# Moving the subtractions of the experts' weights from GpSimd to VectorE, and making the tiles' table in four steps

### What is the reference?

```python
x = x + _L0_gnn_ref(_layernorm(x), adj, L0_gnn_W, L0_gnn_a)
x = x + _L0_ffn_ref(_layernorm(x)[None], L0_ffn_weight, L0_ffn_bias)[0]
x = x + _L1_gnn_ref(_layernorm(x), adj, L1_gnn_W, L1_gnn_a)       # x: 4096 x 128, adj: 4096 x 4096
x = x + _L1_ffn_ref(_layernorm(x)[None], Wg, bg, bias, W1, b1, W2, b2)[0]

def _L1_ffn_ref(x, Wg, bg, bias, W1, b1, W2, b2):                 # W1: 8 x 128 x 256, W2: 8 x 256 x 128
    gate_logits = x_flat @ Wg + bg + bias
    topk_vals, topk_idx = jax.lax.top_k(gate_logits, 2)
    topk_w = jax.nn.softmax(topk_vals, axis=-1)
    combine = (jax.nn.one_hot(topk_idx, 8) * topk_w[..., None]).sum(axis=1)
    h = jax.nn.relu(jnp.einsum('td,edh->teh', x_flat, W1) + b1)
    y = jnp.einsum('teh,ehd->ted', h, W2) + b2
    return jnp.einsum('ted,te->td', y, combine)
```

### What does the change do?

VectorE takes over the subtraction of the last row (panel 4, steps 0, 2, 6 and 7) and the low parts (steps 5, 6 and 7 of the panels 5 and 6, and step 0 of the panel after each). ScalarE no longer writes the scaled weights back: it writes their f16 high parts in one operation, and VectorE scales again as it subtracts. GpSimd keeps its other work, and sends the tokens of panel 1 in one go. The table of the last panel, made behind the masks of step 6, is made in four steps behind those of the steps 2, 4, 5 and 6; its second part (`tile_ends`) stays behind the last masks.

```diff
-        def tile_table(dve, part, chain):
-            link = linker(dve, chain)
+        def tile_table(part, link):
...
+            def tiles_of_experts():
...
+            def experts_of_tiles():
...
+            def columns():
...
+            def rows():
...
+            return tiles_of_experts, experts_of_tiles, columns, rows
...
+            def less_last(dve, q):
+                n = HID * E // SUB
+                cols = slice(n * q, n * q + n)
+                dve.wait_ge(W1_loaded, 16 * 2)
+                nc.vector.tensor_tensor(flat(W1_in)[:, cols], flat(W1_in)[:, cols], flat(W1_last)[:, cols],
+                                        ALU.subtract).then_inc(W1_less, 1)
+
+            def low_of_weights(dve, k, q):
+                whole, parts = ((W1_in, W1_p), (W2_in, W2_p))[k]
+                n = HID * E // SUB
+                cols = slice(n * q, n * q + n)
+                dve.wait_ge(experts_high, SUB * k + q + 1)
+                last = nc.vector.scalar_tensor_tensor(parts[:, 1, cols], flat(whole)[:, cols], SW, parts[:, 0, cols],
+                                                      ALU.mult, ALU.subtract)
+                if q == SUB - 1:
+                    last.then_inc(weights_low, 1)
+
             def after_masks(dve, w, j):
+                if w == 4 and j in (0, 2, 6, 7):
+                    less_last(dve, (0, 2, 6, 7).index(j))
+                if w in (5, 6) and j >= 5:
+                    low_of_weights(dve, w - 5, j - 5)
+                if w in (6, 7) and j == 0:
+                    low_of_weights(dve, w - 6, SUB - 1)
+                if w == PANELS - 1 and j in (2, 4, 5, 6):
+                    table_steps[(2, 4, 5, 6).index(j)]()
...
-                elif j == 6 and w == PANELS - 1:
-                    ends.append(tile_table(dve, 0, table_chain[0]))
-                elif j == 7 and w == PANELS - 1:
-                    tile_ends(dve, 0, ends[0])
...
-                    nc.scalar.mul(flat(whole)[:, cols], flat(whole)[:, cols], SW).then_inc(experts_scaled, 1)
-                    act.wait_ge(experts_scaled, 4 * (w - 5) + q + 1)
-                    nc.scalar.copy(parts[:, 0, cols], flat(whole)[:, cols]).then_inc(experts_high, 1)
+                    nc.scalar.mul(parts[:, 0, cols], flat(whole)[:, cols], SW).then_inc(experts_high, 1)
...
-                        if w == 4:
-                            pool.wait_ge(W1_loaded, 16 * 2)
-                            for q in range(SUB):
-                                send(pool, w - 3, range(2 * q, 2 * q + 2))
-                                cols = slice(n * q, n * q + n)
-                                nc.gpsimd.tensor_tensor(flat(W1_in)[:, cols], flat(W1_in)[:, cols],
-                                                        flat(W1_last)[:, cols], ALU.subtract).then_inc(W1_less, 1)
-                        if w in (5, 6):
-                            for q in range(SUB - 1):
-                                low_of_weights(q)
                         norm_factors(pool, w - 1)
-                        if w in (5, 6):
-                            low_of_weights(SUB - 1).then_inc(weights_low, 1)
                         low_parts(nc.gpsimd, w - 1)
...
         def vector(dve, finish_last):
...
+                tile_ends(dve, 0, table_link)
                 batches = {1: (0, 2), 3: (2, 4), 6: (4, 8), 9: (8, 12), 12: (12, 18)}
                 finish_last(dve, range(0, 2))
```

More of the change, by code:

```diff
@@ L606, in per_tile @@
                 return v.rearrange("p (t o) -> p t o", o=1)
[L608 to L626, removed]
@@ L627, in tile_table @@
-            return link
+            def tiles_of_experts():
+                link(nc.vector.tensor_tensor(count_e, next_row_of[:, part], first_row[:, part], ALU.subtract))
+                link(nc.vector.tensor_tensor(more[:, :, 0:most], per_tile(count_e).to_broadcast((P, E, most)),
+                                             per_expert(iota_m[:, 0:most]).to_broadcast((P, E, most)), ALU.is_gt))
+                link(nc.vector.tensor_reduce(tiles_e, more[:, :, 0:most], AX.X, ALU.add))
+                link(nc.vector.scalar_tensor_tensor(upto, order8, 0.0, per_expert(tiles_e).to_broadcast((P, E, E)),
+                                                    ALU.is_ge, ALU.mult))
+                link(nc.vector.tensor_reduce(tiles_to, upto, AX.X, ALU.add))
@@ new lines, in experts_of_tiles @@
+            def experts_of_tiles():
+                link(nc.vector.tensor_tensor(past[:, 0:n], per_tile(iota_t[:, 0:n]).to_broadcast((P, n, E)),
+                                             per_expert(tiles_to).to_broadcast((P, n, E)), ALU.is_ge))
+                link(nc.vector.tensor_reduce(expert_f[:, cols], past[:, 0:n], AX.X, ALU.add))
+            def columns():
+                link(nc.vector.tensor_tensor(past_n[:, 0:n], past[:, 0:n], per_expert(tiles_e).to_broadcast((P, n, E)),
+                                             ALU.mult))
+                nc.vector.tensor_scalar(col_i[:, cols], expert_f[:, cols], E - 1.0, float(HID), ALU.min, ALU.mult)
+                nc.vector.tensor_scalar(hot_t[:, cols], expert_f[:, cols], expert_row, HOT, ALU.is_equal, ALU.mult)
+                nc.vector.tensor_scalar(row_f[:, cols], expert_f[:, cols], float(PART_TOKENS[part] + P),
+                                        float(PART_BASE[part]), ALU.mult, ALU.add)
@@ new lines, in rows @@
+            def rows():
+                link(nc.vector.tensor_reduce(place_f[:, cols], past_n[:, 0:n], AX.X, ALU.add))
+                link(nc.vector.tensor_tensor(place_f[:, cols], iota_t[:, 0:n], place_f[:, cols], ALU.subtract))
+                nc.vector.scalar_tensor_tensor(row_i[:, cols], place_f[:, cols], float(P), row_f[:, cols],
+                                               ALU.mult, ALU.add).then_inc(table_ready, 1)
+            return tiles_of_experts, experts_of_tiles, columns, rows
@@ L1053, in attention_stage @@
                 W2_loaded = stage_sem(L + "W2_loaded")
-                experts_scaled = stage_sem(L + "experts_scaled")
                 experts_high = stage_sem(L + "experts_high")
@@ L1058, in attention_stage @@
                 weights_low = stage_sem(L + "weights_low")
-                experts = moe_stage(acc_out, weights_low, table_chain)
+                table_link = linker(nc.vector, table_chain[0])
+                experts = moe_stage(acc_out, weights_low, table_chain, table_link)
                 gate_sum = stage_sem(L + "gate_sum")
@@ L1273, in after_masks @@
                     nc.vector.tensor_tensor(expert_row, expert_row, lane, ALU.add)
-            ends = []
+            if layer == 1:
+                table_steps = tile_table(0, table_link)
             @block.vector
@@ L1536, in _, with moe_stage @@
                         add(w - 1)
-                        if w >= 3 and w != 4:
+                        if w >= 3:
                             send(pool, w - 3)
-                        whole, parts = ((W1_in, W1_p), (W2_in, W2_p))[w == 6]
-                        n = HID * E // SUB
-                        def low_of_weights(q):
-                            cols = slice(n * q, n * q + n)
-                            pool.wait_ge(experts_high, SUB * (w - 5) + q + 1)
-                            return nc.gpsimd.tensor_tensor(parts[:, 1, cols], flat(whole)[:, cols], parts[:, 0, cols],
-                                                           ALU.subtract)
-                        if w == 4:
-                            pool.wait_ge(W1_loaded, 16 * 2)
-                            for q in range(SUB):
-                                send(pool, w - 3, range(2 * q, 2 * q + 2))
-                                cols = slice(n * q, n * q + n)
-                                nc.gpsimd.tensor_tensor(flat(W1_in)[:, cols], flat(W1_in)[:, cols],
-                                                        flat(W1_last)[:, cols], ALU.subtract).then_inc(W1_less, 1)
-                        if w in (5, 6):
-                            for q in range(SUB - 1):
-                                low_of_weights(q)
                         norm_factors(pool, w - 1)
-                        if w in (5, 6):
-                            low_of_weights(SUB - 1).then_inc(weights_low, 1)
                         low_parts(nc.gpsimd, w - 1)
                     experts.gpsimd(pool)
-        def moe_stage(acc_out, weights_low, table_chain):
+        def moe_stage(acc_out, weights_low, table_chain, table_link):
             L = "m_"
@@ L1935, in vector @@
                         place(dve, FIRST + 1)
-                        tile_ends(dve, 1, tile_table(dve, 1, table_chain[1]))
+                        link_b = linker(nc.vector, table_chain[1])
+                        for step in tile_table(1, link_b):
+                            step()
+                        tile_ends(dve, 1, link_b)
                     elif g == 5:
```

### Where does the old version spend its time?

The page is one execution under the profiler, slowest core; times in us unless marked ns, Lnnn a source line. Parts: engine busy times, 40 slices in busy tenths (PEclk is TensorE's granted clock), DMA queues, the critical chain, the costliest instruction groups (busy, mean ns, idle before and its releaser), DMA issues.

```text
span 700.9 us, 17238 instructions
## 1 busy us (share of the span) xinstructions
PE 619.0 (88%) x5932; PEld 531.5 (76%) x5932; DVE 568.1 (81%) x1424; ACT 466.4 (67%) x737; POOL 304.6 (43%) x423
## 2 busy tenths in 40 slices
PE   3648899999999999695999999989998989999980
PEld 3537788888888888694788888878787877788860
DVE  5889998898988976878987868797877887757494
ACT  2979888688777873368777575647677546665540
POOL 3721345244343310220032146566766617777771
PEclk9969999999999999897999999999999999999996
DMA  9976797998989700000060041030100216452445
GB/s 163 100 76 59 76 78 74 99 79 78 92 77 96 61 12 0 0 1 18 1 78 16 1 137 34 22 94 26 29 24 8 62 47 155 115 130 67 154 131 165
DMA packets 48946, 47.87 MB, mean 68 GB/s; under 512 B 7493, under 2 KB 42133, under 8 KB 48885
## 3 DMA queue, kind: packets, MB, share of 16 engines
q0 software_dynamic: 22464, 25.08, 31.9%
q1 hardware_dynamic: 25270, 20.44, 12.2%
q10 hardware_dynamic: 1152, 1.57, 0.8%
HBM read 84.74 MB, written 12.66 MB: 139 GB/s over the span
## 4 chain that ended last, share of the span: by engine, by line
PE 45%; issue 3%; ACT 2%; DVE 2%; DMA 1%; POOL 1%; DVEq 0%; ACTq 0%; POOLq 0%
PE PS L1314 31%; PE PS L1729 5%; PE PS L1755 5%; PE PS L1723 1%; PE PS L1698 1%; POOL ys L1671 1%; PE PS L1749 1%; PE PS L1341 1%; ACT work L254 1%; DVE X L1911 1%; DMA V<-ys 1%; ACT turned L473 0%; PE PS L492 0%; DMA ys<-work,mask 0%; PE PS L506 0%
## 5 line engine op out<-in xcount | busy, mean ns | idle before, releaser
L1314 PE MATMUL PS<-V,work 128*128 128x258 f16 x4048 | 457.6, 274 | 30.4 <-DVE work L1205 14.9
L1314 PEld LDWEIGHTS PS<-V,work 128*128 128x128 fp8e4 x4048 | 393.5, 98 | 92.8 <-issue 38.1
L254 ACT ACTIVATE work<-s_row,s_big 128x512 uint8<-128x512 f32 (+1 forms) x270 | 213.1, 862 | 77.4 <-DVE work L1200 70.9
L1200 DVE TENSOR_TENSOR work<-mask,work 128x512 uint32<-128x512 uint32 x128 | 95.2, 744 | 58.8 <-PE PS L1314 45.7
L246 DVE TENSOR_SCALAR work<-s_row,neg_s 128x512 uint8<-128x512 f32 (+1 forms) x242 | 137.9, 571 | 0.0
L210 POOL DMA_DIRECT2D raw<-in_adj x128 | 70.8, 557 | 108.0 <-DVE turned L219 90.8
L1222 DVE TENSOR_TENSOR work<-mask,work 128x512 uint32<-128x512 uint32 x126 | 93.4, 741 | 0.1
L582 POOL DMA_INDIRECT xs<-mask x56 | 62.6, 1118 | 33.5 <-DVE mask L574 16.9
L1511 POOL TENSOR_TENSOR work<-work 128x258 f32<-128x258 f32 x56 | 44.4, 803 | 71.3 <-ACT work L1359 67.9
L1359 ACT ACTIVATE work<-PS,AC 128x258 f32<-128x258 f32 x128 | 52.0, 475 | 33.9 <-PE PS L1314 30.1
L228 ACT ACTIVATE mask<-turned 128x2048 uint16 (+2 forms) x36 | 61.5, 1712 | 8.7 <-DVE turned L219 8.7
(11 more groups left out here) (214 smaller groups left out, 583.7 us busy)
## 6 DMA issues: line engine op xcount, KB each, us to landing
raw<-in_adj POOLq DMA_DIRECT2D x128, 128.0 KB, 6.3
mask<-xs SPq DMA_DIRECT2D x70, 64.5 KB, 1.9
s_row<-s_rows SPq DMA_DIRECT2D x14, 256.0 KB, 3.2
V<-ys SPq DMA_DIRECT2D x7, 512.0 KB, 5.0
X<-in_x SPq DMA_DIRECT2D x8, 256.0 KB, 5.0
mask<-in_L_ffn_W SPq DMA_DIRECT2D x2, 1024.0 KB
out_x<-X ACTq DMA_DIRECT2D x24, 64.0 KB
xs<-raw SPq DMA_DIRECT2D x2, 516.0 KB
```

Source lines behind the costliest of these rows:

```text
L254: last = nc.scalar.activation(gate8[j % 2][:, :, s], s1_row[:, w % 2, :], ACT.Relu, scale=BIG, bias=s2_big[:, SUB * j + s:SUB * j + s + 1])
L1200: nc.vector.tensor_tensor(m1, adj_w, gate8[j % 2].rearrange("p i s -> p (i s)").bitcast(U32), ALU.bitwise_and).then_inc(m1_ready, 1)
L1314: last = nc.tensor.matmul(acc(ib, m), lhs[:, s, ib * P:ib * P + P], V[m][:, SUB * j + s, :], start=(j == 0 and s == 0), stop=(j == PANELS ...
```

### How long did it take before?

| | us |
|---|---|
| median of 3 runs | 704.46 (702.91 to 705.36) |
| profiled execution: its time / its span | 702.61 / 700.9 |
| busy: PE / DVE / ACT / POOL | 619.0 / 568.1 / 466.4 / 304.6 |
| 450 to 460 us: PE / DVE / POOL busy | 9.21 / 9.09 / 8.68 |
| 460 to 470 us: PE / DVE / POOL busy | 7.91 / 9.90 / 7.63 |
| 400 to 530 us: DVE's masks waiting for PE | 16.0 + 6.1 |

### What was expected?

TensorE's mask matmuls were taken to set the pace in the second attention layer; 6.9 us of gaps less 2.4 us staying or coming anew gave a 4.5 us gain, so 700.0 us, range 697.0 to 704.5 us.

### Faster or slower?

The kernel now needs 1.3% less time.

The changed kernel took 694.83 us (694.61 to 695.38), the one before 704.18 us (702.91 to 705.36; four runs of each): a ratio of 0.9872, with a 95% interval of 0.986 to 0.9885. The profiled execution took 695.38 us for a span of 693.7 us; that is 7.2 us less than the one of before, 702.61 us.

The account below looks back on a forecast made before the run.

Parts of the forecast that it names:

- this mechanism: Panels 4 to 6, second attention layer: GpSimd's operations slow VectorE, so masks come late and TensorE stands; without them masks come sooner.
- the charge for VectorE's new work: 2.4 us of gaps stay or come anew, as VectorE's twelve operations (9 us) and table pieces mostly, not wholly, find room.
- the gaps themselves: TensorE's four breaks in the second attention layer: 2.08, 1.60, 1.59 and 1.65 us, together 6.9 us, answered for by moved work.
- The table: Last panel: TensorE's 1.65 us gap before the last step, right behind the table made in one piece, counted among the gaps.
- ScalarE's saving: A copy saved for each chunk is off the path, since VectorE's masks are not seen to wait for ScalarE.
- The way to the slower side: VectorE lacks room; half its added 9 us, less saved contention, become gaps: about 707 us; slower by over 0.3% given 0.10.

### Why the direction was right and the gain was twice the forecast

- **The main cause.** The kernel became faster because GpSimd's subtractions no longer stop VectorE's operations in the panels 4 to 6, where TensorE waits for VectorE's masks. With twelve idle subtractions put back on GpSimd at the old places, whose results nobody reads, the changed kernel took 704.92 us in place of 694.83, all of the gain and a little more; by the traces these three panels took 10.06 us more. In the trace of before one mask operation took 3.69 us beside three subtractions in a row, and 0.66 us in the same place after the change. The prediction had this mechanism, from one operation that took 1.27 us beside GpSimd and 0.55 us without.
- **What fell short: the charge for VectorE's new work.** The prediction took 2.4 us off because part of the gaps would stay or come anew. This is the step that failed. In the panels 4 to 6 nothing stayed: each takes 30.2 us, as panel 3, which had no such work, did before the change. The twelve operations measured 8.6 us in all (estimated: 9), so their price was right; but VectorE's masks still waited 12.3 us (6.4 + 5.9) for TensorE between 446 and 543 us. Only the last panel kept a gap, of 0.65 us ahead of its step 5. VectorE's room had been counted in a trace in which the collisions took part of it: in these three panels it was busy 80.8 us before the change and 79.2 us after, with the new work.
- **What was undersized: the gaps themselves.** In panel 4 the prediction counted the largest gap, 2.08 us; from mark to mark the panel lost 3.53 us (33.72 - 30.19), since gaps of 0.14 and 0.65 us and slower matmuls after each gap (3.68 us for 32 in place of 3.52) belong to it as well. Panels 5 and 6 lost 1.75 and 1.74 us, where 1.60 and 1.59 had been counted. The three together are 1.75 us above their count.
- **The table** was priced too high, with the whole gap of 1.65 us ahead of the last step of the last panel. Made in four pieces, it left 0.65 us ahead of step 5: the last panel gained 0.81 us, and with the table in one piece again the kernel took 696.12 us, 1.3 us more. That this error runs against the one on the other gaps is luck.
- **ScalarE's saving**, one copy less for each chunk of the weights, was called off the path, and it is: with its two operations put back the kernel took 695.12 us, within the spread of the changed one.
- **The sum.** The four panels give 3.53 + 1.75 + 1.74 + 0.81 = 7.83 us by the traces, against a forecast of 4.5: 2.4 us of the difference are the charge, 0.9 the sizes of the gaps. The medians differ by 9.35 us, the profiled executions by 7.23, since the one of before lay 1.57 us below its median and the changed one 0.55 above. A second trace of the kernel before had 0.8 us more in these panels, so 8.65 us there; the remaining 0.7 us stay open.
- **The way to the slower side** supposed that VectorE has no room for its new work in these panels. It had room, as the waits of 12.3 us show. With idle subtractions on GpSimd beside the new work the panels 5 and 6 took 33.2 us each, 1.25 us more than before the change; how much of that is the new work's was not tried.

Which of VectorE's operations stopped differed with what GpSimd did: with GpSimd memsets in the twelve places the masks took 685 ns on average and the gates 792 ns, with subtractions there the masks took 1033 ns and the gates 594 ns (one of them, which met a subtraction, 1.54 us), and with neither 688 and 638 ns. What in the chip makes an operation stop, no row shows.

### What carries over to other kernels?

Where VectorE feeds the engine that sets the pace, look in the timeline for its operations that take a multiple of their usual length (here 3.69 us for 0.69 and 3.16 us for 0.51), and see whether GpSimd runs an element-wise operation at that moment: that work may be cheaper on VectorE itself (0.68 us here) than beside it on GpSimd (1.2 to 1.3 us, in which masks, additions to X and a gate that met it stood still). Price such a change from the whole length of the stage, mark to mark, against a stage without the collision, and not from its largest gap; and count VectorE's room as it will be when the stretched operations have shrunk. Work behind the last masks of a stage is better cut into pieces, but the pieces are worth only what the steps they move to have to spare, about 1 us of 1.65 here.

### What did the runs show of the hardware?

- A VectorE operation that was stopped by a row of three GpSimd operations waited for the whole row, not for one of them: masks took 3.69 and 4.02 us over three subtractions, a gate 3.16 us over three memsets, with the VectorE operation ending 0.3 to 0.6 us after the last.
- GpSimd operations that only write also stopped VectorE, in other operations: beside memsets the gates stretched to 3.16 us and the masks stayed at 0.66 us. I had expected no cost; it was 6.4 us.
- VectorE's small operations with one input for the statistics of X were not stretched where they met a subtraction: in panel 4 of the kernel before, four aggregations (`BATCH_NORM_AGGREGATE`, 465.51 to 465.89 us) fell inside a GpSimd subtraction (465.15 to 466.43 us) and took 0.38 us together, the same as in panel 5 of the changed kernel with none beside them.
